# First attention loads and constants placed inside the projection block

## What was changed

Fifteen tiles now live through both blocks: the attention's loads, its mask and its constants, and the projection's store buffers for odd batches. GpSimd fills the attention's constants within the projection, after it has issued the loads of the first two batches. SyncE issues the attention's loads for head groups 0 and 1 (22 issues) ahead of the stores of the last batch. At the end of the projection SyncE waits only for the stores of the even batches; those of the odd batches, the last among them, are waited for in the attention, before the last batch's head groups are loaded.

```diff
             for n in range(pl.B):
+                if n == pl.B - 1:
+                    sp.wait_ge(v_stored[0], 16)
+                    sp.wait_ge(k_stored[0], 16 * STORES)
+                    sp.wait_ge(q_stored[0], 16 * STORES)
+                    for I in range(2):
+                        load_heads(sp, pl, keep, I, scr["k"][0, I], scr["q"][0, I], scr["v"][0, I])
+                        sp.dma_start(keep["mask"][:, I], io["mask"].rearrange("b (t p) s -> (b t) p s", p=P)[I]
+                                     ).then_inc(mask_in[I], 16)
+                store(n, n % 2, n < 2)
-            for u in range(2):
-                sp.wait_ge(v_stored[u], 16 * (pl.B // 2))
...
+            sp.wait_ge(v_stored[0], 16 * (pl.B // 2))
+            sp.wait_ge(k_stored[0], 16 * STORES * (pl.B // 2))
+            sp.wait_ge(q_stored[0], 16 * STORES * (pl.B // 2))
...
-            over(pool, pl.B, 2, load)
+            for n in range(pl.B):
+                load(n, n % 2, n < 2)
+                if n == 1:
+                    pool.wait_ge(const_ready, 3)
+                    attend_constants(nc, pl, pool, keep, consts)
...
+def load_heads(sp, pl, keep, I, k, q, v):
+    u, DK = I % 2, pl.DK
+    for dst, src, spans in ((keep["ks"], k, pl.k_spans), (keep["qs"], q, pl.q_spans)):
+        parts = src.rearrange("(r j) n -> r j n", j=pl.HG)
+        for term, part, n in spans:
+            sp.dma_start(dst[term * DK:(term + n) * DK, u], parts[part * DK:(part + n) * DK]
+                         ).then_inc(keep["loaded"][u], 16)
+    sp.dma_start(keep["vs"][:, u, 0:pl.KB * pl.HG * pl.VS], v).then_inc(keep["loaded"][u], 16)
+
+def attend_constants(nc, pl, pool, keep, sems):
...
+    nc.gpsimd.memset(ks[KR:KR + SHIFT], -1.0).then_inc(consts, 1)
+    pool.wait_ge(consts, 1)
+    nc.gpsimd.memset(onesb[:], 1.0).then_inc(consts, 1)
...
 # attend, SyncE:
-            sp.wait_ge(blank_ready, 1)
-            sp.wait_ge(consts, 1)
             for I in range(pl.ITER):
                 u = I % 2
+                if I == pl.ITER - G:
+                    sp.wait_ge(keep["v_stored"], 16 * (pl.B // 2))
+                    sp.wait_ge(keep["k_stored"], 16 * STORES * (pl.B // 2))
+                    sp.wait_ge(keep["q_stored"], 16 * STORES * (pl.B // 2))
                 if I >= 2:
                     sp.wait_ge(pv_done, 2 * HG * (I - 1))
...
 # attend, TensorE:
-            pe.wait_ge(consts, 10 + TILES)
```

More of the change, by code:

```diff
@@ L40, in __init__ @@
         self.VS = self.DK + 1
+        self.SHIFT = 3
         self.TILES = self.QT * self.HG
@@ L61, in over, with project @@
         body(i, i % step, i < step)
-def project(nc, pl, io, scr):
+def project(nc, pl, io, scr, keep):
     QT, KB, KD, S, S2, D = pl.QT, pl.KB, pl.KD, pl.S, pl.S2, pl.D
@@ L90, in project @@
         kf = sb("p_kf", [P, 2, KD, S2])
-        qp = sb("p_qp", [P, 2, 3, KD, S], BF16)
-        kp = sb("p_kp", [P, 2, 3, KD, S2], BF16)
-        vp = sb("p_vp", [P, 2, pl.G, KB, pl.HG, pl.VS])
+        qp = [sb("p_qp", [P, 3, KD, S], BF16), keep["qp"]]
+        kp = [sb("p_kp", [P, 3, KD, S2], BF16), keep["kp"]]
+        vp = [sb("p_vp", [P, pl.G, KB, pl.HG, pl.VS]), keep["vp"]]
         ring_a = [psum(f"p_ra{i}") for i in range(4)]
@@ L102, in project @@
         id0 = sem("p_id0")
+        consts = [sem(f"p_a_{n}") for n in ("consts", "set0", "blank_ready")]
         ln_stats = sem("p_ln_stats")
@@ L111, in project @@
         k_split = sem("p_k_split")
-        k_stored, q_stored, v_stored = ([sem(f"p_{n}_stored{u}") for u in range(2)] for n in "kqv")
+        k_stored, q_stored, v_stored = ([sem(f"p_{n}_stored"), keep[f"{n}_stored"]] for n in "kqv")
+        loaded, mask_in = keep["loaded"], keep["mask_in"]
         own = sem("p_own")
@@ L128, in store @@
                 sp.wait_ge(v_used, (n + 1) * VF)
-                sp.dma_start(scr["v"][n].rearrange("g p c -> p g c"), vp[:, u].rearrange("p g k h c -> p g (k h c)")
+                sp.dma_start(scr["v"][n].rearrange("g p c -> p g c"), vp[u][:].rearrange("p g k h c -> p g (k h c)")
                              ).then_inc(v_stored[u], 16)
@@ L136, in store @@
                                 sp.dma_start(scr[name][n, 2 * m + g, i * 64:(i + 1) * 64, :],
-                                             parts[64 * g:64 * (g + 1), u, i, m, :]).then_inc(kept[u], 16)
-            over(sp, pl.B, 2, store)
-            for u in range(2):
-                sp.wait_ge(v_stored[u], 16 * (pl.B // 2))
-                sp.wait_ge(k_stored[u], 16 * STORES * (pl.B // 2))
-                sp.wait_ge(q_stored[u], 16 * STORES * (pl.B // 2))
+                                             parts[u][64 * g:64 * (g + 1), i, m, :]).then_inc(kept[u], 16)
+            for n in range(pl.B):
[11 more added lines that the diff above has]
+            sp.wait_ge(q_stored[0], 16 * STORES * (pl.B // 2))
         @block.gpsimd
@@ L150, in _ @@
                                     pattern=[[-1, P]], channel_multiplier=1).then_inc(const_ready, 1)
-            nc.gpsimd.memset(vp[:, :, :, :, :, pl.DK:pl.DK + 1].rearrange("p u g k h c -> p (u g k h) c"), 1.0).then_inc(const_ready, 1)
+            for u in range(2):
+                nc.gpsimd.memset(vp[u][:, :, :, :, pl.DK:pl.DK + 1].rearrange("p g k h c -> p (g k h) c"), 1.0).then_inc(const_ready, 1)
             def load(n, u, first):
@@ L241, in _ @@
             nc.vector.tensor_scalar(bqs[:], bq[:], float(pl.DK) ** -0.5, None, ALU.mult).then_inc(bqs_ready, 1)
-            dve.wait_ge(const_ready, 2)
+            dve.wait_ge(const_ready, 3)
             done = [0]
@@ L274, in split @@
                     dve.wait_ge(kept[u], 16 * STORES * (n // 2))
-                w, p1, p2, p3 = whole[:, u], parts[:, u, 0], parts[:, u, 1], parts[:, u, 2]
+                w, p1, p2, p3 = whole[:, u], parts[u][:, 0], parts[u][:, 1], parts[u][:, 2]
                 link(nc.vector.tensor_copy(p1, w))
@@ L287, in batch @@
                         ins = nc.vector.tensor_tensor(
-                            vp[:, u, :, 2 * f + i, :, 0:pl.DK],
+                            vp[u][:, :, 2 * f + i, :, 0:pl.DK],
                             ring_v[f % 4][:, i * D:(i + 1) * D].rearrange("p (g h d) -> p g h d", g=pl.G, h=pl.HG),
@@ L298, in _ @@
             over(dve, pl.B, 2, batch)
+def load_heads(sp, pl, keep, I, k, q, v):
[7 more added lines that the diff above has]
+def attend_constants(nc, pl, pool, keep, sems):
+    KR, KB, HG, VW, VS, TILES = pl.KR, pl.KB, pl.HG, pl.VW, pl.VS, pl.TILES
+    SHIFT = pl.SHIFT
+    ks, vs, ident, identb, big, onesb, floor, stack, blank, row_of = (
+        keep[n] for n in ("ks", "vs", "ident", "identb", "big", "onesb", "floor", "stack", "blank", "row_of"))
+    consts, set0, blank_ready = sems
+    nc.gpsimd.memset(ks[KR:KR + SHIFT], -1.0).then_inc(consts, 1)
+    pool.wait_ge(consts, 1)
+    nc.gpsimd.memset(onesb[:], 1.0).then_inc(consts, 1)
+    nc.gpsimd.memset(floor[:], -FLOOR / P).then_inc(consts, 1)
+    nc.gpsimd.memset(ident[:], 0.0).then_inc(set0, 1)
+    nc.gpsimd.memset(row_of[:], 0.0).then_inc(set0, 1)
+    nc.gpsimd.memset(blank[:], 0.0).then_inc(set0, 1)
+    nc.gpsimd.memset(stack[:], 0.0).then_inc(set0, 1)
+    nc.gpsimd.memset(vs[:, :, KB * HG * VS:KB * HG * VS + VW - VS], 0.0).then_inc(set0, 1)
+    pool.wait_ge(set0, 5)
+    nc.gpsimd.memset(blank[:].rearrange("p (r c) -> p r c", c=pl.DX)[:, :, pl.DX - 1:pl.DX], 1.0
+                     ).then_inc(blank_ready, 1)
+    nc.gpsimd.affine_select(out=ident[:], in_=ident[:], compare_op=ALU.not_equal, fill=1.0, base=0,
+                            pattern=[[-1, P]], channel_multiplier=1).then_inc(consts, 1)
+    for c in range(P // VW):
+        nc.gpsimd.affine_select(out=stack[:], in_=stack[:], compare_op=ALU.not_equal, fill=1.0, base=-VW * c,
+                                pattern=[[-1, VW]], channel_multiplier=1).then_inc(consts, 1)
+        pool.wait_ge(consts, 5 + c)
+    nc.gpsimd.tensor_scalar(big[:], ident[:], -FLOOR, None, ALU.mult).then_inc(consts, 1)
+    nc.gpsimd.tensor_copy(identb[:], ident[:]).then_inc(consts, 1)
+    for i in range(TILES):
+        nc.gpsimd.memset(row_of[:, i, i:i + 1], 1.0).then_inc(consts, 1)
 def attend(nc, pl, io, scr, keep):
@@ L312, in attend @@
     NT, NH = pl.ITER * TILES, pl.ITER * HG
-    SHIFT = 3
+    SHIFT = pl.SHIFT
+    STORES = 3 * 2 * pl.KD
     PAIRS = KB // 2
@@ L325, in attend @@
         sem = lambda name: ctx.enter_context(nc.semaphore(name))
[L327 to L335, removed]
+        qs = keep["qs"]
+        ks = keep["ks"]
+        vs = keep["vs"]
+        ident = keep["ident"]
+        identb = keep["identb"]
+        big = keep["big"]
+        onesb = keep["onesb"]
+        floor = keep["floor"]
+        stack = keep["stack"]
         sc = sb("a_sc", [P, SCORES, S2])
@@ L349, in attend @@
         outT = sb("a_outT", [P, 2, S])
-        blank = sb("a_blank", [P, scr["disp_z"].shape[2]])
+        blank = keep["blank"]
         rden = sb("a_rden", [P, 2, QT])
```

(46 more changed lines are left out.)

## What the kernel has to compute

```python
def attention(query, key, value, Wq, bq, Wk, bk, Wv, bv, Wo, bo, mask, topk):
    q = (query @ Wq.T + bq).reshape(Bn, Sq, H, DK).transpose(0, 2, 1, 3)
    k = (key @ Wk.T + bk).reshape(Bn, -1, H, DK).transpose(0, 2, 1, 3)
    v = (value @ Wv.T + bv).reshape(Bn, -1, H, DK).transpose(0, 2, 1, 3)
    scores = jnp.einsum('bhqd,bhkd->bhqk', q, k) / sqrt(DK)
    scores = jnp.where(mask[:, None] == 0, NEG, scores)
    vals, idx = jax.lax.top_k(scores, 32)
    p = softmax(vals)
    ...
x = x + tanh(g_xattn[0]) * attention(layernorm(x), ctx_1024, ctx_1024, ...)
x = x + tanh(g_ffn[0]) * experts(layernorm(x), ...)
```

## Where the time went without the edit

| what | before |
|---|---|
| median of three runs | 3043.23 us |
| profiled execution, its time | 3044.7 us |
| profiled execution, span | 3042.7 us |
| 0 to 190 us (projection): TensorE / VectorE / ScalarE / GpSimd busy | 149.69 / 135.39 / 43.66 / 13.47 us |
| 190 to 207 us: TensorE / VectorE / ScalarE / GpSimd busy | 0.00 / 0.00 / 0.00 / 11.34 us |
| 190 to 207 us: mean busy share of the DMA engines | 0.42 |
| 400 to 2100 us (attention): TensorE / VectorE / ScalarE / GpSimd busy | 1440.24 / 1630.81 / 1426.90 / 1367.94 us |
| granted TensorE clock, 207 to 260 us, and 260 to 400 us | 0.68, 1.00 |

### One profiled run, no edit

How to read it: one execution, slowest core, us unless ns; L and a number is a source line. 1 busy time by engine, 2 the same in 40 slices (tenths; PEclk the granted TensorE clock), 3 DMA queues, 4 the chain that set the end, 5 groups by cost and what they waited for, 6 DMA issues and landing times. The chain is left out here.

```text
span 3042.7 us, 68497 instructions
## 1 busy us (share of the span) xinstructions
PE 2558.6 (84%) x18828; PEld 1635.5 (54%) x18829; DVE 2583.0 (85%) x18341; ACT 1848.3 (61%) x2384; POOL 1748.4 (57%) x3806
## 2 busy tenths in 40 slices
PE   7938888888888888888888888834654999999998
PEld 5513444444444444444444444412544999999998
DVE  6859999999999999999999999758554777777674
ACT  2218898898988988988889898811121222222222
POOL 1028888888888888888888888700161211211112
PEclk9969999999999999999999999955766999999999
DMA  6851112121121121211212112011332232222221
GB/s 204 256 146 24 40 37 63 28 50 49 28 63 37 35 55 37 63 28 36 63 28 62 37 28 63 2 42 43 93 116 105 68 73 67 57 61 68 54 46 17
DMA packets 106571, 187.82 MB, mean 62 GB/s; under 512 B 26320, under 2 KB 68560, under 8 KB 103120
## 3 DMA queue, kind: packets, MB, share of 16 engines
q1 hardware_dynamic: 79952, 153.41, 18.6%
q0 software_dynamic: 17920, 29.52, 4.7%
q10 hardware_dynamic: 8320, 0.56, 0.2%
HBM read 123.87 MB, written 61.64 MB: 61 GB/s over the span
## 5 line engine op out<-in xcount | busy, mean ns | idle before, releaser
L607 DVE MAX8 a_cand<-a_sc 128x8 f32<-128x43 f32 (+1 forms) x12288 | 1571.3, 196 | 33.8 <-ACT a_sc L546 33.8
L546 ACT COPY a_sc<-a_ps_s 128x1024 f32<-128x1024 f32 x512 | 521.0, 1018 | 142.4 <-PE a_ps_s L447 139.5
L557 ACT ACTIVATE a_pT<-a_ps_e 128x1024 f32<-128x1024 f32 x512 | 522.1, 1020 | 88.3 <-PE a_ps_e L468 85.1
L464 PE MATMUL a_ps_e<-a_floor,a_onesb 128*128 128x384 bf16 x1024 | 336.9, 329 | 196.6 <-ACT a_pT L557 193.5
L1485 POOL DMA_INDIRECT out<-e_y,e_xin x80 | 124.0, 1550 | 609.4 <-ACT e_y L1610 579.3
L539 ACT ACTIVATE a_side<-a_sc,a_next_under 128x1024 bf16<-128x1024 f32 x384 | 445.6, 1160 | 3.0 <-POOL a_next_under L727 2.6
L466 PE MATMUL a_ps_e<-a_big,a_side 128*128 128x128 bf16 x4096 | 394.7, 219 | 0.0
L466 PEld LDWEIGHTS a_ps_e<-a_big,a_side 128*128 128x128 bf16 x4096 | 313.5, 97 | 145.6 <-issue 1.1
L468 PE MATMUL a_ps_e<-a_qs,a_ks 99*128 99x512 bf16 x1024 | 390.8, 382 | 0.0
L501 PE MATMUL a_ps_o<-a_pT,a_vs 128*32 128x512 f32 x2048 | 368.7, 601 | 1.1 <-ACT a_pT L557 1.1
L1542 PE MATMUL e_ps_gu<-e_xh,e_wl 128*128 128x256 f32 x1280 | 361.9, 283 | 5.2 <-DVE e_xl L1621 5.2
(11 more groups left out here) (213 smaller groups left out, 5252.7 us busy)
## 6 DMA issues: line engine op xcount, KB each, us to landing
a_mask<-in_mask SPq DMA_DIRECT2D x32, 512.0 KB, 6.2
scr_k<-p_kp SPq DMA_DIRECT2D x96, 128.0 KB, 4.5
a_ks<-scr_k SPq DMA_DIRECT2D x32, 384.0 KB, 4.6
a_qs<-scr_q SPq DMA_DIRECT2D x192, 64.0 KB, 5.2
scr_disp<-a_blank SPq DMA_DIRECT2D x16, 650.0 KB, 7.6
e_xin<-scr_disp SPq DMA_DIRECT2D x40, 260.0 KB, 2.8
scr_v<-p_vp SPq DMA_DIRECT2D x8, 1088.0 KB, 4.9
a_vs<-scr_v SPq DMA_DIRECT2D x32, 272.0 KB, 5.3
```

The source lines that it names most:

```text
L464: nc.tensor.matmul(ps_e[:, i * S + OWN * P:(i + 1) * S], onesb[:], floor[:], start=True, stop=False)
L546: nc.scalar.copy(sc[:, T % SCORES, :], ps_s[:]).then_inc(copied, 1)
L557: nc.scalar.activation(pT[:, 2 * n:2 * n + 2, :].rearrange("p k q -> p (k q)"), ps_e[:], ACT.Exp).then_inc(expd, 1)
L607: ins = nc.vector.max(c[:, 8 + n:8 + n + 7 * CH + 1:CH], sc[:, T % SCORES, pl.cut[n]:pl.cut[n + 1]])
```

## A guess before measuring

SyncE's issuing was to end last, at 194.4 us, bringing the first score from 207.95 to near 195: 13 us gained, less 0.5 to 1 us for constants and lost pauses, hence 3031 us, range 3027.5 to 3035.5.

## Measured

The kernel needs nearly the same time, 0.38% less.

The median is 3031.64 us (six runs, 3030.43 to 3034.14) against 3043.17 us of the kernel before (six runs): a ratio of 0.9962, with a 95% interval of 0.9952 to 0.9972. The kernel is 11.5 us faster. The profiled execution took 3030.43 us with a span of 3028.5 us.

What follows compares the result with a forecast made beforehand.

Steps and rivals of the forecast that it cites:

- The main cause: Between projection and attention: removing constants, loads and last landing brings the first score from 207.95 to near 195, 13 us.
- The limit: At the projection's close: SyncE's issuing, 22 loads before the last stores, ends last at 194.4 us; first score near 195.
- Two terms: At the change of block: SyncE's issuing, loads 10.1 and stores 15.9 us, and 0.5 to 1 us taken off the gain.
- two things: GpSimd's constants beside VectorE's first batch, and engines entering attention without their former pause: 0.5 to 1 us off together.
- the sum: SyncE, from 168.36 us: loads 10.1, V store 0.6, K 7.5, Q 7.8, done at 194.4; a few tenths for block change.
- a gap of 18 us: From the attention block's opening at 189.68 to the first score at 207.95: 13 us go, the other five or so stay.
- The rival: SyncE's mixed queue: issues at twice the distance, 52 us, first score 13 us later, 3056 us; 0.03 for slower by over 0.2%.

## Review

### Why the prediction was right

**The main cause, as forecast.** The forecast was 3031 us, and 3031.64 us were measured. Before, nothing computed between the projection's end and the first score at 207.95 us: the last stores were issued and landed, then GpSimd filled the constants, then the loads were issued and landed. The change took constants, loads and landing out of this chain. With it the first score starts at 194.99 us and the kernel takes 11.5 us less (3043.17 to 3031.64 us). That the end follows the first score was assumed; fourteen traces show it. With the first score anywhere from 174.84 to 207.95 us, the part of the span after it stays at 2831 to 2835 us.

**The limit, as forecast.** The prediction said that SyncE's issuing would become what ends last, with 22 loads in front of 25 stores, that it would be done at 194.4 us and that the first score would come near 195. It was done at 194.28 us and the score came at 194.99. In the run in which ScalarE issued the 22 loads, spread over the batches before, SyncE was done at 187.27, the score came at 187.97 us and the kernel took 3023.19 us: again 0.7 us after SyncE's last issue. That this is mostly the price of issuing, and not the DMA engines being full, shows in the last twelve Q stores: they took 7.80 us in the kernel before, with the DMA engines busy for 0.49 of the time, and 8.29 us after, with 1.03. The Trainium skill says, in "DMA: Bandwidth & Descriptors", section "Issuing engines are not separate DMA queues", that issuing from several engines saves only the sequencer's time, "which is usually small relative to the DMA itself". That this time is saved agrees with the trace, although there the bytes also moved earlier. That it is small holds here for one transfer (0.69 us of issuing for each of the last twelve Q stores, against a median of 4.0 us from issue to landing), but not for a row of them: 47 issues took 27.0 us, and moving 22 of them to another queue brought the first score some 7.6 us forward.

**Two terms that made up for each other.** The closeness of 194.28 to 194.4 is partly luck, because the profiled run of the changed kernel started 1.2 us earlier than that of before. Counted from VectorE's first cast of the K parts, the first score moved by 11.8 to 12.2 us and not by 13. The prediction then took 0.5 to 1 us off for two things that the traces don't show as a loss. GpSimd's constants do lengthen VectorE's first layer norm (from 5.35 to 6.08 us, first operation to last, and 5.34 us with the constants put back), but the K path runs on TensorE meanwhile: from its first matmul to the K cast it took 16.3 to 17.5 us in all fourteen traces, with the constants beside it or without. Nor did entering the attention without a pause cost anything: the span behind the first score was 2833.0 and 2833.5 us in the two traces of the changed kernel, and 2833.8 and 2834.8 us before. The change of block takes 0.71 us, which the sum had as a few tenths. What cost about 1 us instead was issuing: from the end of the seventh batch's stores to the last issue SyncE took 27.2 us, where the sum had 26.0. So the deduction stood for about the right amount, but for the wrong reason.

**Where the 12 us come from.** The prediction summed constants, loads and landing as one gap and priced only the landing, at 1.9 us. With the constants alone moved, the first score came about 9 us earlier and the kernel took 3032.43 us beside 3029.98 us for the full change on the same chip. The times alone don't settle this: in the earlier runs they were 3032.09 and 3031.64 us, 11.6 and 11.5 us below the kernel before on the same chip. The start of the first score, counted from the first cast of the K parts, tells them apart in two traces of each (168.1 and 168.5 us against 165.2 and 165.5). With the loads early and the landing deferred, but the constants at their old place, it took 3043.92 us: no gain. So three quarters of the gain are the constants, and the rest of the change adds some 3 us only behind them, because its 22 issues delay SyncE's last issue by 7.5 to 7.7 us, while the early loads save the 9 to 9.5 us that the loads and their landing took behind the block's opening. The deferred landing is worth 1.3 us of these 3: with the wait for the last stores put back, the first score came 1.99 us after SyncE's last issue instead of 0.71, and the kernel took 3033.15 us.

**What the prediction left unseen.** It counted a gap of 18 us, from the attention block's opening at 189.68 us to the first score, and held that five of them would stay. The opening is no floor; VectorE's end is. With K and Q stored in 4 transfers each, the loads issued three batches earlier, and the last batch's K and Q stores issued in the attention block, the first score came 0.34 us after VectorE's last operation, at 174.84 us, and the kernel took 3010.54 us (0.9897 of before): some 20 us below the tested change.

**The rival.** The prediction's way to no gain was that loads and stores in one queue would space their issues at twice the distance. In this change it hardly happened: the last twelve Q stores took 8.29 us instead of 7.80, and 9.48 us at most in the other traces with the loads in front of them. But the mechanism exists. With the 22 loads put ahead of the fifth batch's stores, the twelve K stores behind them took 11.58 us; there SyncE's pauses of 2 to 3 us a batch were too short to catch up, and the first score came at 183.00 us instead of the 177 that was expected.

### What to carry to other kernels

In this kernel the block closed only when SyncE had issued its last DMA (the first score came 0.7 us after it, with 22 loads in its queue and without), so count the issues (here 0.46 us for a load, 0.63 us for a store) as work of an engine, and see whether it is what ends last. Parts of one gap do not add up: work that is moved off a serial chain is worth nothing while another chain still ends at the old time, so test the parts alone and together. Before crediting a shift of a microsecond or two, measure it from a common event inside the trace, since the start of the program itself moved by 2 us from run to run.

### What the runs showed of the hardware that was not expected

- The time that SyncE needs for an issue depends on what is under way. A store of 64 rows took 0.63 us, and 0.97 us (11.58 / 12) behind 22 loads when the DMA engines were full (busy share 1.03). A store of 192 rows took 0.64 us (Q, 2.57 for four) in one place (busy share 0.50) and 1.50 us in another (1.03).
- The same rows cost fewer issues: nine in place of 25 for each batch, for the same bytes.
- From one execution to the next the program's own start varied: the first K cast came between 28.61 and 30.86 us, in the kernel before as well (30.70 and 29.96). It follows the landing of the first loads from DRAM: the first matmul waited for p_ctxT or p_bv and started between 11.62 and 13.72 us.
